# Graph attention's weighted sum: zeros written in 25 pieces, one wait of VectorE's step left out

## The chip, the cores and the metric

The kernel runs on one NeuronCore of a Trainium2 chip. The metric is the time of the whole program on the device in microseconds, and lower is better. It is one long program of many phases; the change touches one of them, the graph attention of the second layer.

## What is computed

The reference is a two-layer network on a graph of 6250 nodes with 256 features. Each layer adds a graph convolution, an attention-like mix and an expert network to the features. The part that matters here is the second layer's graph step, an attention over the edges in 8 heads of 32 features:

```python
x_proj = (x @ W).reshape(n, H, D)
alpha_src = jnp.einsum('nhd,hd->nh', x_proj, a_src)
alpha_dst = jnp.einsum('nhd,hd->nh', x_proj, a_dst)
row, col = (edge_index[0], edge_index[1])
e = alpha_src[row] + alpha_dst[col]
m = jax.ops.segment_max(e, col, num_segments=n)
e_exp = jnp.exp(e - m[col])
s = jax.ops.segment_sum(e_exp, col, num_segments=n)
att = e_exp / (s[col] + 1e-16)
out = jax.ops.segment_sum(att[:, :, None] * x_proj[row], col, num_segments=n)
```

The edges are sorted by their target node, so that 128 edges in a row fall into one window of 128 nodes.

## The kernel before, in words

`graph1_phase` (from L2532) handles the edges in 880 steps of 128 edges. A step needs the projected rows of its 128 source nodes (fetched by GpSimd), a 128x128 one-hot matrix of the targets (made by ScalarE), and one matmul on TensorE that adds the weighted rows up by target. Sixteen steps (`U` is 16) are a **turn**; there are 55 turns, counted here from 0 to 54. What each engine does in a turn:

- **GpSimd (POOL)**, `gathers`: 16 indirect DMAs (L2625), one for a step, into `ring`. The ring has room for three turns (`RINGS` is 3). A quarter of a ring is written again only when VectorE has weighted the four steps that lay there.
- **VectorE (DVE)**, `turn` (from L2763): per step one `weigh` (L2750 and L2751: gathered rows times the step's weights, into one of four buffers `weighted`) and, two steps later, one `add` (L2758 to L2760: the matmul's result from PSUM added to the window's sum in `XN`). Between them stand the small operations of the next turn's softmax weights (`runs`, `ends`, `chain`, `rescaled`, `carried`, `argument`, `diagonal`). The last two adds of a turn stand behind its last weigh. At the start of each turn the engine's sequencer loads four registers that say which windows the steps belong to (L211, a helper); until they are loaded the turn's first weigh isn't issued.
- **ScalarE (ACT)**: two operations per step for the one-hot matrix (L2836, L2840), and in step 2 `scores` (L2817), which reads what GpSimd has gathered for the **next** turn and waits for all of it.
- **TensorE (PE)**: per step one f32 matmul of 264 columns (L2910, two passes in the records), and in step 1 a transpose of the next turn's scores (L2883), for which the later matmuls stand in line.

Each engine runs its own instructions strictly in order. On VectorE three turns, one for each ring, are written out one after the other and make the body of a loop (`Fori`, L2800) that runs 18 times; turn 54 stands behind it. The loop's branch goes back 17 times. So VectorE's turns come in the order first (turns 0, 3, 6 and so on), second, third, branch back, first again. ScalarE has a loop of the same kind (L2868). Ahead of its loop VectorE zeroes `XN` with one memset over 13200 columns (L2639), makes some constants and does the first turn's softmax part.

The waits are counters: `s_pa` counts matmuls, `s_acc` adds, `s_pr` weighs. In the listings of the order below the engine's counters have names of earlier phases that share the same semaphore: `s_go_11391` is `s_pa`, `s_b1_637` is `s_acc`, `s_w_12934` is `s_wt` (the turn's weights are there), `s_tp_12930` is `s_fm`, `s_mn_12929` is `s_rs`.

Of the kernel before, what the change touches and what calls it, by code (L numbers as in the profile page):

```python
# [17 lines left out]
T = 50  # L18
# [12 lines left out]
AW = GW + 4  # L31
# [5 lines left out]
def cut(buf, at, *dims):  # L37

    whole = buf[tuple([slice(None)] * len(buf.shape))]
    return bass.AP(whole.tensor, whole.offset + at, [list(whole.ap[0]), *[list(d) for d in dims]])  # L40
# [161 lines left out]
U = 2 * BATCH  # L202
# [2329 lines left out]
def graph1_phase(nc, g):  # L2532
# [7 lines left out]
    with phase(nc, names, ["s_rows", "s_n0", "s_n1", "s_n2"]) as (held, sems):  # L2540
# [53 lines left out]
        def fin(k):  # L2594
            return k + 1 + U
# [4 lines left out]
        with nc.Block() as block:  # L2600
# [34 lines left out]
            def _(dve):  # L2635
                dve.sem_inc(s_pr, RINGS * U)
                dve.sem_inc(s_acc, U)
                dve.sem_inc(s_arg, RINGS)
                dve.memset(cut(g.XN, 0, [1, T * AW]), 0.0).then_inc(s_z, 1)  # L2639
                dve.memset(RB[:, U:U + 1], NEG)  # L2640
                dve.memset(SB[:, RINGS - 1, U:U + 1], NEG)
                dve.memset(cut(PN, 3 * P, [3 * P + 1, RINGS]), 0.0)
# [103 lines left out]
                                             op1=ALU.mult).then_inc(s_rs, 1)  # L2746

                def weigh(i, b, j):
                    k = i * U + j
                    dve.wait_ge(s_pa, fin(k - 4))  # L2750
                    dve.tensor_tensor(out=PR[:, j % 4, :].rearrange("p (h d) -> p h d", d=HW1),  # L2751
                                      in0=cut(RG, (b * U + j) * XW, [HW1, H], [1, HW1]),
                                      in1=cut(WT, b * P + j, [U, H], [0, HW1]), op=ALU.mult).then_inc(s_pr, 1)
# [9 lines left out]
                def turn(i, b, n):  # L2763

                    nb = (b + 1) % RINGS
                    packs = turn_windows(nc, g, i, mybir.EngineType.DVE)
                    dve.wait_ge(s_wt, i + 1)
                    for j in range(U):
                        weigh(i, b, j)
                        if j == 1:  # L2770
                            scale(i, packs)
                            dve.wait_ge(s_rs, i + 1)
                        if j >= 2:
                            add(i, j - 2, packs)
                        if n is None:
                            continue
                        if j == 2:
                            runs(i + 1, nb, n)
                        if j == 4:
                            ends(i + 1)  # L2780
                        if j == 6:
                            chain(i + 1, nb)
                        if j == 7:
                            rescaled(i + 1)
                        if j == 9:
                            carried(i + 1)
                            argument(i + 1, nb)
                        if j == 10:
                            diagonal(i + 1)
                    for j in (U - 2, U - 1):  # L2790
                        add(i, j, packs)
# [280 lines left out]
```

## Time and profile before

| | |
|---|---|
| median of 3 runs | 5437.14 us |
| lowest and highest | 5421.52 and 5447.06 us |
| the profiled execution's own time | 5432.89 us |
| its span, from first to last instruction | 5431.1 us |
| mean granted TensorE clock | 0.789 |

The profile is one execution. Its rows name an engine, the line, what is written and read, a count, the busy time and the mean duration in ns; behind a bar stands the time in which the engine was idle just before these instructions, and what ended most of that. "issue" means that the profile shows nothing that the engine waited for: its sequencer was busy with instructions that do no work on data, or had none to run. DMA queue q14 carries instructions to the engines' sequencers, not data. The graph step of the second layer lies between 3269 and 4465 us of the span.

### The profile page before, as it was taken

Reading aid. Unit: us, or ns where it says so; the run is one execution under the profiler, and the core shown is the slowest. Engines: PE = TensorE matmul, PEld = TensorE weight load, DVE = VectorE, ACT = ScalarE, POOL = GpSimd, SP = SyncE. Lnnn points to the kernel's source line nnn. Section 1 sums busy time; section 2 is a strip of 40 time slices with the busy share of each in tenths; the row PEclk is TensorE's granted clock in tenths of the full one; section 3 lists DMA queues with packets and bytes.
Section 4 is the critical chain, followed back from the end, with each engine's and each line's share of the span. In section 5 each row is a group of like instructions: output and inputs, shape, how many; then the busy total and the mean of one; then the engine's idle time right before and its main releaser. Section 6 shows DMA issues by size and latency. Waiting matters only on the chain. (4 is left out here: it accounts for less than half of the span.)

```text
span 5431.1 us, 86827 instructions
## 1 busy us (share of the span) xinstructions
PE 3664.3 (67%) x14954; PEld 2292.5 (42%) x14955; DVE 3365.2 (62%) x8775; ACT 1713.2 (32%) x5347; POOL 2865.8 (53%) x2394
## 2 busy tenths in 40 slices
PE   0677667677899999550865995666766764049990
PEld 0333322222677777440643563333433434026660
DVE  4555567676999999651445556777777776024443
ACT  1233344343233223110002434555555551001110
POOL 1655488688788888113013326777777731510006
PEclk9888788788999999855558996777677775579995
DMA  8465577677677677705223104444444420431114
GB/s 281 90 109 103 103 120 118 97 117 99 107 107 104 102 102 99 212 30 173 89 86 129 41 18 111 118 120 117 115 115 116 116 61 2 178 134 63 62 57 143
DMA packets 425013, 578.86 MB, mean 107 GB/s; under 512 B 65828, under 2 KB 361083, under 8 KB 422260
## 3 DMA queue, kind: packets, MB, share of 16 engines
q0 software_dynamic: 184000, 280.60, 30.2%
q1 hardware_dynamic: 211176, 245.10, 14.9%
q10 hardware_dynamic: 29664, 51.54, 2.5%
q14 instruction: 149, 1.22, 0.1%
q8 instruction: 24, 0.39, 0.0%
HBM read 321.80 MB, written 256.05 MB: 106 GB/s over the span
## 5 line engine op out<-in xcount | busy, mean ns | idle before, releaser
L355 POOL DMA_INDIRECT agg<-rows,idx x880 | 1524.2, 1732 | 494.9 <-ACT rows L333 266.7
L2625 POOL DMA_INDIRECT ring<-projected,ix x880 | 866.0, 984 | 349.1 <-issue 235.6
L2910 PE MATMUL pa<-weighted,one_hot 128*128 128x264 f32 x1760 | 755.3, 556 | 337.7 <-DVE weighted L2751 326.4
L368 PE MATMUL pr<-XN,mt 128*128 x1760 | 670.1, 470 | 21.2 <-ACT rows L333 0.4
L2910 PEld LDWEIGHTS pa<-weighted,one_hot 128*128 128x128 f32 x1760 | 389.1, 256 | 603.6 <-issue 319.2
L1964 POOL DMA_INDIRECT y_in<-expert_out,expert_row x150 | 143.7, 958 | 857.6 <-PEq L1957 809.1
L339 ACT ACTIVATE mt<-pm 128x128 f32<-128x128 f32 x880 | 242.0, 275 | 754.6 <-PE pm L377 743.3
L2751 DVE TENSOR_TENSOR weighted<-ring,step_weight 128x264 f32<-128x264 f32 x880 | 365.5, 420 | 134.4 <-issue 126.2
L333 ACT ACTIVATE rows<-pr 128x260 f32<-128x260 f32 x880 | 341.0, 387 | 306.4 <-PE pr L368 280.2
L2840 ACT ACTIVATE one_hot<-distance,ones 128x128 f32<-128x128 f32 x880 | 353.4, 402 | 249.2 <-PE pa L2910 228.8
L2760 DVE TENSOR_TENSOR XN<-pa,XN 128x264 f32 x880 | 376.5, 428 | 83.1 <-PE pa L2910 58.0
L1095 PE MATMUL py<-z,WS 128*128 128x256 f32 x1700 | 399.7, 379 | 0.2 <-DVE z L1000 0.2
L368 PEld LDWEIGHTS pr<-XN,mt 128*128 128x128 f32 x1760 | 301.3, 214 | 126.3 <-issue 98.9
L377 PE MATMUL pm<-same_src,one_hot 128*128 128x128 bf16 x880 | 205.5, 233 | 206.2 <-ACT mt L339 147.7
L1095 PEld LDWEIGHTS py<-z,WS 128*128 128x128 f32 x1700 | 322.9, 190 | 45.4 <-DVE z L1000 0.6
L2836 ACT ACTIVATE distance<-iota,step_rel 128x128 f32<-128x128 f32 x880 | 341.4, 388 | 1.8
L1795 ACT ACTIVATE ha<-hb 128x512 f32<-128x512 f32 (+1 forms) x190 | 89.1, 469 | 796.9 <-DVE hb L1830 793.4
L1900 PE MATMUL ph<-XN,xt 128*128 x760 | 280.5, 529 | 31.2 <-issue 26.3
L915 PE MATMUL acc<-z,v 128*32 128x288 f32 (+1 forms) x1600 | 180.2, 531 | 166.5 <-DVE z L862 166.4
L1890 PE MATMUL px<-ident,xi 128*128 128x128 f32 x380 | 76.5, 338 | 304.4 <-DMA xi<-expert_in 304.4
L1922 PE MATMUL py<-w,ht 128*128 (+1 forms) x1028 | 280.5, 426 | 0.8 <-DVE ht L1854 0.8
L377 PEld LDWEIGHTS pm<-same_src,one_hot 128*128 128x128 bf16 x880 | 86.5, 98 | 445.6 <-issue 411.6
(379 smaller groups left out, 6249.2 us busy)
## 6 DMA issues: line engine op xcount, KB each, us to landing
src_rows<-srows SPq DMA_DIRECT2D x110, 512.0 KB
agg<-WS ACTq DMA_DIRECT2D x16, 1625.0 KB, 27.3
agg_in<-agg SPq DMA_DIRECT2D x40, 650.0 KB, 7.1
xi<-expert_in SPq DMA_DIRECT2D x190, 128.0 KB, 2.1
expert_out<-yo ACTq DMA_DIRECT2D x190, 128.0 KB, 1.7
expert_in<-zeros SPq DMA_DIRECT2D x47, 512.0 KB, 5.2
agg<-rows,idx POOLq DMA_INDIRECT x880
ring<-projected,ix POOLq DMA_INDIRECT x880
```

Of the source, the lines that this page charges most:

```text
L333: act.activation(self.R[:, j % BATCH, :], self.pr[:, j % 2, 0:GW], ACT.Copy).then_inc(self.s_rc, 1)
L355: pool.indirect_dma_start(out=self.g.agg[a][:, :], out_offset=bass.IndirectOffsetOnAxis(ap=self.IDX[:, h, j:j + 1], axis=0), in_=self.R[:, ...
L368: pe.matmul(self.pr[:, j % 2, 0:GW], self.MT[:, j % 4, :], cut(self.g.XN, at * GW, [1, GW]), start=True, stop=True).then_inc(self.s_r, 1)
L377: pe.matmul(self.pm[:, 0:P], self.OH[:, j // BATCH, j % BATCH, :], self.S[:, j // BATCH, j % BATCH, :], start=True, stop=True).then_inc(se ...
L1095: last = pe.matmul(py[:, q, 0:M], g.WS[:, q, f, :], Z[:, f, :], start=False, stop=f == PAIRS - 1)
L1900: last = pe.matmul(ph[:, u, 0:HID], XT[:, u, c * P:(c + 1) * P], cut(g.XN, e * HID + W1 + c * NE * HID, [1, HID]), start=c == 0, stop=c == 1)
L2625: pool.indirect_dma_start(out=RG[:, b, j, :], out_offset=None, in_=flat(g.xp, 0, [XW, NP], [1, XW]), in_offset=bass.IndirectOffsetOnAxis(a ...
L2751: dve.tensor_tensor(out=PR[:, j % 4, :].rearrange("p (h d) -> p h d", d=HW1), in0=cut(RG, (b * U + j) * XW, [HW1, H], [1, HW1]), in1=cut(W ...
L2760: dve.tensor_tensor(out=cut(g.XN, at * AW, [1, AW]), in0=pa[:, j % 4, 0:AW], in1=cut(g.XN, at * AW, [1, AW]), op=ALU.add).then_inc(s_acc, 1)
L2836: act.activation(DF[:, j % 4, :], g.iota[:, :], ACT.Abs, bias=cut(g.rel, k, [1, 1]), scale=-1.0).then_inc(s_df, 1)
L2840: act.activation(OH[:, j % 4, :], DF[:, j % 4, :], ACT.Relu, bias=g.ones[:, 0:1], scale=-1.0).then_inc(s_oh, 1)
L2910: pe.matmul(pa[:, j % 4, 0:AW], OH[:, j % 4, :], PR[:, j % 4, :], start=True, stop=True).then_inc(s_pa, 1)
```

## The change

The memset is cut into 25 pieces of two tiles each (528 columns; together the same 13200), of which the last one raises `s_z`. In `weigh` the wait for the matmul of four steps before is left out. It is implied by others: from step 3 of a turn on, VectorE has already waited for a later matmul in the add just before, and in the first steps of a turn it has done all adds of the turn before.

```diff
@@ -2636,7 +2636,9 @@
                 dve.sem_inc(s_pr, RINGS * U)
                 dve.sem_inc(s_acc, U)
                 dve.sem_inc(s_arg, RINGS)
-                dve.memset(cut(g.XN, 0, [1, T * AW]), 0.0).then_inc(s_z, 1)
+                for t in range(0, T, 2):
+                    last = dve.memset(cut(g.XN, t * AW, [1, 2 * AW]), 0.0)
+                last.then_inc(s_z, 1)
                 dve.memset(RB[:, U:U + 1], NEG)
@@ -2746,8 +2748,6 @@
                 def weigh(i, b, j):
-                    k = i * U + j
-                    dve.wait_ge(s_pa, fin(k - 4))
                     dve.tensor_tensor(out=PR[:, j % 4, :].rearrange("p (h d) -> p h d", d=HW1),
```

The order of VectorE at the start of the phase, ahead of its loop, before:

```order
L2639 MEMSET XN 128x13200
L2640 MEMSET state_after 8x1
L2641 MEMSET state_before 8x1
L2642 MEMSET penalty_in 128x3
L2643 MEMSET other_run 8x897
```

and now:

```order
L2640 MEMSET XN 128x528 x25
L2642 MEMSET state_after 8x1
L2643 MEMSET state_before 8x1
L2644 MEMSET penalty_in 128x3
L2645 MEMSET other_run 8x897
```

All that follows on VectorE lies 24 instructions later in its program. Nothing else moves there.

The order of VectorE at the start of the loop's body (L2800 is the loop, L211 the loading of registers; L2751 is the weigh, L2760 the add), before:

```order
L2800 ISA
L211 TENSOR_LOAD step_windows
L211 ISA x8
L2767 REGISTER_ALU
L2750 ISA [waits s_w_12934]
L2751 TENSOR_TENSOR weighted<-ring,step_weight 128x264 [waits s_go_11391]
L2750 REGISTER_ALU
L2751 TENSOR_TENSOR weighted<-ring,step_weight 128x264 [waits s_go_11391]
L2743 REGISTER_ALU [waits s_tp_12930]
L2745 ISA [waits s_b1_637]
L2745 SCALAR_TENSOR_TENSOR XN<-fm,XN 128x264
L2750 REGISTER_ALU [waits s_mn_12929]
```

and now:

```order
L2800 ISA
L211 TENSOR_LOAD step_windows
L211 ISA x8
L2767 REGISTER_ALU
L2751 TENSOR_TENSOR weighted<-ring,step_weight 128x264 [waits s_w_12934]
L2751 TENSOR_TENSOR weighted<-ring,step_weight 128x264
L2745 ISA [waits s_tp_12930]
L2747 ISA [waits s_b1_637]
L2747 SCALAR_TENSOR_TENSOR XN<-fm,XN 128x264
L2751 TENSOR_TENSOR weighted<-ring,step_weight 128x264 [waits s_mn_12929]
```

Three register instructions of each turn are gone, those that worked out the value for the wait in steps 0 to 2. From step 3 on the value was at hand, the wait was a field of the weigh itself, and no instruction goes.

Counted in the built program with all instructions (the listing above leaves waits that stand alone out), the loop's body has 372 before and 363 now. Six of them (L2725) write an accumulator that the trace shows as an instruction of its own, so that the engine runs 378 and 369. No other engine's program changes.

## Rows read from the trace of the kernel before

**Rows 1.** The page: the instructions' DMA queue (packets, MB, share); two costly groups.

```profile
q14 instruction: 149, 1.22, 0.1%
...
L2625 POOL DMA_INDIRECT ring<-projected,ix x880 | 866.0, 984 | 349.1 <-issue 235.6
L2910 PE MATMUL pa<-weighted,one_hot 128*128 128x264 f32 x1760 | 755.3, 556 | 337.7 <-DVE weighted L2751 326.4
```

**Rows 2.** VectorE's line L2751: what ended its idle time (us, times).

```profile
  issue: 126.2, 54
```

**Rows 3.** Timeline, VectorE, second turn to third: start, duration, line, what, [idle before].

```profile
3648.49 0.78 DVE L2751 TENSOR_TENSOR weighted<-ring,step_weight 128x264 f32<-128x264 f32 x2 [1.31 <-issue]
```

**Rows 4.** Timeline, VectorE and TensorE, third turn to first, over the branch back.

```profile
3622.56 0.43 DVE L2760 TENSOR_TENSOR XN<-pa,XN 128x264 f32 x1 [0.40 <-PE pa L2910]
3627.55 0.78 DVE L2751 TENSOR_TENSOR weighted<-ring,step_weight 128x264 f32<-128x264 f32 x2 [4.55 <-issue]
...
3628.11 1.24 PE L2910 MATMUL pa<-weighted,one_hot 128*128 128x264 f32 x2 [5.76 <-DVE weighted L2751]
```

**Rows 5.** DMA, queue q14, stretches 3623.1 to 3648.49 and 3331 to 4452.

```profile
q14 instruction: 3, 0.02, 0.3%
...
q14 instruction: 90, 0.74, 0.2%
```

**Rows 6.** DMA, queue q14, the 0.3 us from 3623.7 and those from 3650.3.

```profile
q14 instruction: 1, 0.01, 11.2%
...
q14 instruction: 1, 0.01, 6.4%
```

**Rows 7.** Timelines over other branches back: VectorE's loop L482, ScalarE's loop L2868.

```profile
354.91 0.69 DVE L557 TENSOR_REDUCE ss<-sq 128x16 f32<-128x512 f32 x1 [0.43 <-issue]
...
3619.53 0.40 ACT L2840 ACTIVATE one_hot<-distance,ones 128x128 f32<-128x128 f32 x1
3620.04 0.40 ACT L2836 ACTIVATE distance<-iota,step_rel 128x128 f32<-128x128 f32 x1
```

**Rows 8.** Windows 3330.07 to 3864.91, 3627.55 to 3648.49, 4432.43 to 4451.50: length, busy (count), granted clock.

```profile
3330.07:3864.91 534.84, 372.44 (x1008) 210.25 (x1008) 402.60 (x1360) 313.88 (x936) 408.08 (x416) 0.74 0.44 118
...
3627.55:3648.49 20.94, 16.97 (x40) 10.18 (x40) 16.11 (x55) 12.36 (x37) 16.07 (x17) 0.58 0.44 118
...
4432.43:4451.50 19.07, 12.75 (x40) 6.65 (x40) 15.75 (x54) 11.88 (x35) 0.00 (x0) 0.91 0.00 0
```

**Rows 9.** Start of turn 1: last gather of turn 2, first weigh, scores of turn 2.

```profile
3330.07 0.95 POOL L2625 DMA_INDIRECT ring<-projected,ix  x1 [0.30 <-issue]
...
3331.39 0.43 DVE L2751 TENSOR_TENSOR weighted<-ring,step_weight 128x264 f32<-128x264 f32 x1 [1.30 <-issue]
...
3333.04 0.42 ACT L2817 ACTIVATE scores<-ring 128x128 f32<-128x128 f32 x1 [3.00 <-DMA ring<-projected,ix]
```

**Rows 10.** Near the phase's end: the last gather, the first weigh of turn 53.

```profile
4416.93 1.03 POOL L2625 DMA_INDIRECT ring<-projected,ix  x1 [0.30 <-issue]
...
4432.43 0.43 DVE L2751 TENSOR_TENSOR weighted<-ring,step_weight 128x264 f32<-128x264 f32 x1 [1.32 <-issue]
```

**Rows 11.** Around the start of turn 3: last gather of turn 4, first weigh.

```profile
3371.42 0.95 POOL L2625 DMA_INDIRECT ring<-projected,ix  x1 [0.30 <-issue]
...
3375.33 0.43 DVE L2751 TENSOR_TENSOR weighted<-ring,step_weight 128x264 f32<-128x264 f32 x1 [4.40 <-issue]
```

**Rows 12.** POOL's waits from 3865 to 4418: us, times, longest.

```profile
POOL ring L2625 <- DVE weighted L2751: 28.1, 54, 2.6
```

**Rows 13.** VectorE's sequencer at L2750: operation, count, ns least/median/most, first and last start.

```profile
L2750 DVEq ALU_OP  x144: 40/40/40, 3299.9 to 4433.6; - x144
```

**Rows 14.** Timeline of VectorE and ScalarE at the start of the phase.

```profile
3272.14 11.06 DVE L2639 MEMSET XN<- 128x13200 f32 x1 [6.02 <-issue]
...
3293.77 0.42 DVE L2679 TENSOR_TENSOR_SCAN max_before<-penalty_in,st 128x128 f32<-128x128 f32 x1 [3.07 <-PE st L2883]
...
3312.61 0.41 ACT L2817 ACTIVATE scores<-ring 128x128 f32<-128x128 f32 x1 [10.89 <-DMA ring<-projected,ix]
```

## Prediction

> **What bounds the kernel now.** The page shows that the gathers and the weighted matmul are the two costliest groups of the whole program [rows 1]; both belong to the phase that the change touches, which runs from 3269 to 4465 us. So I read its turns. Within a turn TensorE sets the pace: the adds wait for its matmuls. At the end of a turn this turns round. The last add stands ahead of the next turn's first weigh on VectorE, behind it come register loads, and TensorE has nothing to do until the weigh is done. That gap is 1.31 us from the second turn of the loop's body to the third [rows 3], but 4.55 us from the third to the first, where the loop branches back; TensorE idles 5.76 us there [rows 4]. All 54 boundaries together cost 126.2 us of "issue" [rows 2]. With 1.31 us for each, 55.5 us are left for the 17 branches back: **3.26 us extra for a branch back**.
>
> What the extra is, the instruction queue shows: five packets come in a round of three turns. Three come at the branch back and just behind it, one in the second turn, one in the third [rows 5]; 90 in the stretch of 17 rounds, where 17 times 5 is 85. The one in the second turn starts within 0.3 us of 3650.3, 1.9 us behind that turn's first weigh at 3648.49 [rows 3, 6]; the one in the third starts by 3672.6, 3.1 us behind its first weigh at 3669.34, which in the order of the program is about 128 instructions further (a turn has 126). So a packet carries about 128 instructions, the loop of 378 touches four such blocks, and one more is fetched ahead when the fourth is entered. Five do not seem to fit: the first is gone when the branch wants it. The Trainium skill (Vector Engine (DVE) Microarchitecture Reference, section 1.2) states 64 bytes for an instruction, which would be 128 in the 8.2 KB that a packet has on the page; the trace agrees.
>
> Where fewer blocks are touched, the branch back is cheap. VectorE's loop at L482 has 219 instructions; its branch back shows 0.43 us of idle time, with no packet in the queue from 354.4 to 548.8, its second and third pass. ScalarE's loop L2868 has 296 instructions in this very phase, and over its branch back the operations start 0.51 us apart, 0.1 us more than usual [rows 7]. Its fetches would be packets of the same queue, and a round has no more than VectorE's five.
>
> **The second bound** stands close behind. GpSimd's gathers take 984 ns on the mean, and 0.30 us lie between them. From 3330.07 to 3864.91 it made 416 gathers, 26 turns, in 534.84 us: **20.57 us per turn**, with hardly a wait [rows 8]. In turn 1 its last gather for turn 2 starts 1.3 us ahead of the turn's first weigh, and scores waits 3.00 us for the landing [rows 9]: there GpSimd is the bound. Later it runs ahead, since VectorE and TensorE need 21.17 us per turn (4432.43 less 3331.39, over 52 turns [rows 9, 10]), and waits for them: up to 2.6 us, from 3865 us on [rows 12]. Its lead at turn 53 is 15.5 us [rows 10].
>
> **The change, part by part.**
>
> *The place of the loop.* The packet in the second turn is asked for about 1.2 us before it shows (at the branch back the first one starts by 3624.0, and the last add ahead of the branch at 3622.56 [rows 4, 6]), so about at the turn's scale operation, instruction 140 to 143 of the loop. Block borders therefore lie 12 to 15 instructions into the loop, and every 128 from there. The 24 new instructions ahead put the loop's start 9 to 12 behind a border. It now runs 369, so it ends at 378 to 381 of 384: three blocks, with the one fetched ahead four, as ScalarE's and L482's loops have. A miss of 3.26 us becomes a branch like L482's with 0.43 us: 2.8 us, 17 times: **47.9 us** of VectorE's and TensorE's way.
>
> *The wait.* The wait itself never held anything, since the adds ahead had waited for more. Of the three register instructions per turn one stood right ahead of the first weigh, where the sequencer is what everybody waits for: such an instruction takes 0.04 us [rows 13], and with the step to the next I take 0.09. 54 times 0.09 is 4.7 us; the other two lie beside the engine's work and cost nothing. If that is wrong, it is 0 or three times as much, 14 us.
>
> *The memset.* It shows 11.06 us, behind 6.02 us without work [rows 14]. In 25 pieces it costs the same plus 24 starts; 0.06 us each, I estimate, as VectorE's short gaps elsewhere: 1.4 us. Before the first scan the engine waits 3.07 us for TensorE, which covers that, and later the scores of turn 1 wait 10.89 us for their gathers [rows 14], which covers more. So nothing is seen of it. The bounds: 0, and all 25 pieces held for a gather's pitch of 1.25 us, 31 us, of which about 14 are covered.
>
> *What is late next.* VectorE and TensorE alone would go from 21.17 to (1101.04 - 47.9 - 4.7) / 52 = 20.16 us per turn. GpSimd needs 20.57 and has no lead to live on at turn 1. So it becomes the bound through all turns, and the phase ends by its pace. Its last gather for turn 2 starts at 3330.07, that for turn 54, 52 turns later, at 3330.07 + 1069.7 = 4399.7, where now it starts at 4416.93. Turn 53's first weigh comes 1.3 us later if GpSimd binds sharply; since turns of low clock take longer than 20.57 (20.94 at 0.58, 19.07 at 0.91 [rows 8]), some lag builds up, as in turn 3, where the weigh comes 3.9 us behind [rows 11]. I take that: 4403.6 instead of 4432.43. Turns 53 and 54 need no more gathers and run as before. **28.8 us less**; what follows the phase starts behind a barrier and just moves. By the profile's own time 5432.9 gives 5404.1; the median of the runs shown is 4.2 us higher, so 5437.1 - 28.8 = **5408 us**.
>
> The gain of VectorE's and TensorE's way, 52.6 us, is cut nearly in half. The bounds of this case: pace of 20.4 to 20.7 and lag of 1.3 to 10 give 40 down to 16 us, so 5397 to 5421.
>
> **The rivals.**
>
> *The misses stay.* The Trainium skill (Runtime: NRT & Kernel Launch, Instruction fetch mechanics) tells of pages of 256 instructions, of which two are held while the next is fetched; a branch out of that window stalls. As a mechanism of this kernel: the loop lies in two such pages, entering the second fetches a third, and the first is gone at the branch. Against it stand the two loops of rows 7, which come back without a stall though they too cross borders. If it holds here, only the 4.7 us of the register instructions come: 5432. The same time comes if my border is off by so much that four blocks remain. Chance 0.09.
>
> *Slower: the loop's tail hangs over.* Three instructions to spare are few. If the border lies just ahead of the loop's branch, the block behind is entered right before the branch, and its successor is asked for at that moment. Fetches follow each other at some 2.5 us (of the three at the branch back, the others start within 0.3 us of 3626.3 and 3628.7), so the wanted first block waits for one more: 3.26 becomes 5.8 us, 17 times 2.5 is 42 us more, less the 4.7: 5475. It decides at a miscount of 3 to 6 instructions. Chance 0.04.
>
> *The clock stays low.* If TensorE's granted clock falls to the lower of its two levels (1.2 GHz) for nearly all turns, as in turn 15 (0.58 over 20.94 us [rows 8]), each turn takes 20.94 - 0.09 + 0.43 / 3 = 20.99, and 52 turns 1092 instead of 1101 us: 10 us, 5427. For it: the clock in the stretch of 26 turns is only 0.74. Against it: the turn at 0.58 follows a long gap and the one at 0.91 a short one [rows 4, 8, 10], and gaps only get shorter. Chance 0.06.
>
> *GpSimd doesn't bind.* If its pace were faster with fewer disturbances (undisturbed ones of 0.95 us [rows 9 to 11] would give 16 x 1.25 = 20.0 us), the whole 52.6 us show, and some 9 more if turns behind the branch get the clock of the others: 5375 to 5384. Chance 0.04, since 26 turns without waits say 20.57.
>
> **How the numbers follow.** The forecast case has 0.77 and spans 5397 to 5421. A difference under 0.5% (27 us here) can hardly be told from none: the border lies at 5410, in the middle of that case. Half of it, 0.41, and the 0.04 of the last rival are faster by more; 0.36 of it, the misses that stay and the low clock are within: 0.51; slower 0.04. The range leaves out the slower rival and the one without GpSimd's bound, and reaches to the times of those in which little happens: 5394 to 5434.
>
> **What would show it.** In the profile after: the "issue" time ahead of L2751 at some 75 us instead of 126, with about 1.7 us at the branch back; some 64 packets in q14 instead of 149; scores waiting for gathers in most turns and not in 11; GpSimd without waits over 0.3 us for VectorE's weighs; TensorE's idle time in step 1 of a turn. If q14 keeps its 149 packets, the placing failed. If it falls and the time falls by 50 us, GpSimd's pace was misread. If the waits of scores don't grow and the time stays, look at the clock.

## The result, and the profile after

The changed kernel takes **5408.07 us** (median of 5 runs, 5405.85 to 5412.55) against 5437.14 us for the kernel before: a ratio of 0.9949, 95% interval 0.9929 to 0.9968. The profiled execution took 5405.85 us, with a span of 5404.1 us. The forecast was 5408 in a range of 5394 to 5434. How much of that is merit is seen term by term below: some of the terms missed in opposite directions.

The page of the changed kernel; first the instructions' queue (packets, MB, share), then the groups of [rows 1] and the weighs:

```profile
q14 instruction: 64, 0.52, 0.0%
...
L2625 POOL DMA_INDIRECT ring<-projected,ix x880 | 858.1, 975 | 335.6 <-issue 252.3
L2910 PE MATMUL pa<-weighted,one_hot 128*128 128x264 f32 x1760 | 767.6, 559 | 259.7 <-DVE weighted L2751 239.6
...
L2751 DVE TENSOR_TENSOR weighted<-ring,step_weight 128x264 f32<-128x264 f32 x880 | 364.4, 419 | 79.3 <-issue 76.1
```

149 packets have become 64, and the "issue" time ahead of the weighs fell from 126.2 us [rows 2] to 76.1. In the stretch of the loop the queue is nearly still, with 7 packets where [rows 5] had 90 (the DMA view, 3331 to 4438):

```profile
q14 instruction: 7, 0.06, 0.0%
```

The branch back, in the timelines of VectorE and of TensorE. These rows answer [rows 4]: 4.55 us have become 1.67, and TensorE's idle time fell from 5.76 to 3.35 us.

```profile
3681.47 0.43 DVE L2760 TENSOR_TENSOR XN<-pa,XN 128x264 f32 x1 [0.28 <-DVE XN L2760]
3683.57 0.78 DVE L2751 TENSOR_TENSOR weighted<-ring,step_weight 128x264 f32<-128x264 f32 x2 [1.67 <-issue]
```

```profile
3684.13 1.24 PE L2910 MATMUL pa<-weighted,one_hot 128*128 128x264 f32 x2 [3.35 <-DVE weighted L2751]
```

Who is late now? The waits from 3375 to 4360 us (us in all, times, longest), of ScalarE, of VectorE and of GpSimd:

```profile
ACT scores L2817 <- DMA ring<-projected,ix: 185.8, 48, 4.0
```

```profile
DVE max_before L2681 <- PE st L2883: 69.7, 48, 2.0
```

```profile
POOL ring L2625 <- issue: 220.6, 723, 0.3
POOL ring L2625 <- DVE weighted L2751: 14.3, 47, 0.3
```

In each of the 48 turns of this stretch scores waits for the gathers, and the softmax chain behind it (`max_before` is its first operation on VectorE) waits in each too; GpSimd never waits longer than 0.3 us. GpSimd has become the bound, as forecast.

The same 48 turns, 3 to 50, in the windows view: length; busy time (count) of PE, PEld, DVE, ACT and POOL; granted clock; DMA share; GB/s. First the kernel before, then the changed one:

```profile
3375.33:4392.54 1017.21, 715.27 (x1920) 404.73 (x1920) 767.10 (x2593) 595.23 (x1779) 768.13 (x780) 0.73 0.43 117
```

```profile
3376.47:4359.59 983.12, 727.66 (x1920) 379.91 (x1920) 763.49 (x2592) 599.04 (x1776) 748.81 (x769) 0.73 0.43 118
```

34.1 us less in 16 rounds of three turns: 63.58 us for a round have become 61.45, at the same mean clock.

### The profile page after: what moved, and what is told of

Read it like the earlier page. It is cut to its first block and busy times, and to the rows that moved or that the text cites. A ratio compares the mean times of both kernels' runs of the same rounds, so it can differ in the third digit from the quotient of the medians.

```text
span 5404.1 us, 86685 instructions
## 1 busy us (share of the span) xinstructions
PE 3675.0 (68%) x14952; PEld 2265.2 (42%) x14955; DVE 3345.9 (62%) x8799; ACT 1717.0 (32%) x5347; POOL 2858.0 (53%) x2394
## 5 line engine op out<-in xcount | busy, mean ns | idle before, releaser
L2910 PE MATMUL pa<-weighted,one_hot 128*128 128x264 f32 x1760 | 767.6, 559 | 259.7 <-DVE weighted L2751 239.6
L2910 PEld LDWEIGHTS pa<-weighted,one_hot 128*128 128x128 f32 x1760 | 376.8, 252 | 539.0 <-issue 257.4
L2751 DVE TENSOR_TENSOR weighted<-ring,step_weight 128x264 f32<-128x264 f32 x880 | 364.4, 419 | 79.3 <-issue 76.1
L2760 DVE TENSOR_TENSOR XN<-pa,XN 128x264 f32 x880 | 376.9, 428 | 49.8 <-DVE XN L2760 31.8
```

What stands on the lines that cost most here:

```text
L2760: dve.tensor_tensor(out=cut(g.XN, at * AW, [1, AW]), in0=pa[:, j % 4, 0:AW], in1=cut(g.XN, at * AW, [1, AW]), op=ALU.add).then_inc(s_acc, 1)
L2910: pe.matmul(pa[:, j % 4, 0:AW], OH[:, j % 4, :], PR[:, j % 4, :], start=True, stop=True).then_inc(s_pa, 1)
```

## The experiments

A time or a ratio below is against runs of the kernel before on the same chip in the same hour, whose medians were 5430.5 us (the two edits alone, the wait from step 3 on, 6 later), 5437.4 (9 later, 12 earlier, the gathers cut) and 5435.1 (TensorE's columns cut). "Gap" is VectorE's idle time ahead of the first weigh behind the branch back. The edits shown are against the changed kernel; where the same cut was made in the kernel before too, the text says so. They are cut to the lines that matter.

### The two edits, one at a time

**Pieces alone**, with the wait of every step kept. The loop begins where the changed kernel's does, and is 9 instructions longer.

```diff
                 def weigh(i, b, j):
+                    k = i * U + j
+                    dve.wait_ge(s_pa, fin(k - 4))
```

> Only the 25 memset pieces; the wait in each weigh stays, so the loop keeps its 378 instructions and starts at the changed kernel's place, 9 to 12 behind a block's border. It then ends at 387 to 390: its last 3 to 6 instructions hang over into a fourth block. Theory of the blocks: the branch back misses again, as in the kernel before; q14 shows 149 packets or more. If the block behind is asked for right before the branch, the wanted one comes a fetch later: the gap before the first weigh grows from 4.55 to about 7 us, and the time to about 5475 us (17 times 2.5 us on top of 5437). If nothing stands in line, about 5437. Rival, that the gain came from the memset pieces or from elsewhere and not from the loop fitting: 5408 to 5415.

5448.09 us (5439.03 to 5455.93), ratio 1.0027 (1.0014 to 1.0040): slower than before, by the misses that became dearer. The page's queue, and VectorE's timeline over a branch back:

```profile
q14 instruction: 149, 1.22, 0.1%
```

```profile
3698.45 0.43 DVE L2762 TENSOR_TENSOR XN<-pa,XN 128x264 f32 x1 [0.63 <-DVE XN L2762]
3704.13 0.78 DVE L2753 TENSOR_TENSOR weighted<-ring,step_weight 128x264 f32<-128x264 f32 x2 [5.25 <-issue]
```

The mean gap is 5.33 us against 4.56 before: 0.77 us more, 17 times, 13 us (the page's issue time ahead of all weighs rose by as much, from 126.2 to 139.0). The time rose by about 15 by the ratio, where 38 were expected for this case. So the rival with the tail over the border exists, but at a price of 0.77 us and not 2.5. Half of this change, the memset cut up, is a loss by itself.

**No wait alone**, the memset in one piece: the loop starts at the old place and is 9 instructions shorter.

```diff
-                for t in range(0, T, 2):
-                    last = dve.memset(cut(g.XN, t * AW, [1, 2 * AW]), 0.0)
-                last.then_inc(s_z, 1)
+                dve.memset(cut(g.XN, 0, [1, T * AW]), 0.0).then_inc(s_z, 1)
```

> Only the wait of the weigh left out, the memset in one piece: the loop has 369 instructions but starts 12 to 15 ahead of a border, so that it touches four blocks. Theory of the blocks: misses stay (4.5 us before each first weigh behind the branch back, 149 packets), and only the register instructions are saved: 5432 to 5437 us. Rival, that the wait itself held VectorE or TensorE: well under 5430, with fewer idle microseconds of TensorE within turns.

5431.1 us (5420.75 to 5440.75), ratio 0.9992 (0.9979 to 1.0005): no difference that can be told. The queue keeps its 149 packets, and the mean gap its 4.55 us. The gaps without a branch are 1.22 us and not 1.31, so the register instruction ahead of the first weigh was worth the 0.09 us that the forecast gave it.

**The wait kept from step 3 on**, in the changed kernel. Here it is part of the weigh's own instruction and needs no register instruction of its own ahead, so the loop has the same 369 instructions.

```diff
                 def weigh(i, b, j):
+                    k = i * U + j
+                    if j >= 3:
+                        dve.wait_ge(s_pa, fin(k - 4))
```

> The changed kernel with the wait put back in steps 3 to 15, where it costs no instruction of its own: the loop has the same 369 instructions at the same place. Theory: the wait never ends last, so the time is that of the changed kernel, 5408 us within 3, and 64 packets. Rival, that waiting for it costs in itself: 13 waits of 0.02 to 0.09 us in 55 turns, 15 to 60 us where VectorE's sequencer is the bound, so 5415 or more.

5407.63 us (5402.27 to 5411.23), ratio 0.9946 (0.9929 to 0.9962), 64 packets: as the changed kernel, and the issue time ahead of the weighs is the same 76.1 us. So nothing is seen of a wait for a count long reached. (Where the gathers bind, as here, a small cost on VectorE could hide; but the kernel before, where they do not, was no faster without any of these waits.) What counted were the instructions that the wait brought with it, and they by their place. **Neither edit alone gains; together they do**, since only both bring the loop into three blocks. (By the border found below, a loop of 378 would fit too if it began 0 to 6 instructions behind it. That wasn't tried.)

### Where the border is

The changed kernel with its loop moved, by more pieces of the memset or by fewer: 6 later, 9 later, 12 earlier. The loop itself is untouched.

```diff
-                for t in range(0, T, 2):
-                    last = dve.memset(cut(g.XN, t * AW, [1, 2 * AW]), 0.0)
+                for c in range(6):
+                    dve.memset(cut(g.XN, c * 48, [1, 48]), 0.0)
+                dve.memset(cut(g.XN, 6 * 48, [1, 2 * AW - 6 * 48]), 0.0)
+                for t in range(2, T, 2):
+                    last = dve.memset(cut(g.XN, t * AW, [1, 2 * AW]), 0.0)
```

> The changed kernel with 6 more memset pieces ahead (the same columns in all), so that the loop starts and ends 6 instructions later: 384 to 387 behind the border, and three blocks hold 384. Theory: the branch or the instructions right before it lie over the border, misses are back, about 149 packets, and the time is at least that of before, about 5435 us, up to 5475 if the wanted block waits for another fetch. Rival, that my border is off by over 3 instructions: 64 packets and 5408 us.

5403.42 us (one run), 64 packets, a gap of 1.63 us: it still fits. VectorE's timeline over a branch back:

```profile
3677.81 0.43 DVE L2763 TENSOR_TENSOR XN<-pa,XN 128x264 f32 x1 [0.28 <-DVE XN L2763]
3679.87 0.78 DVE L2754 TENSOR_TENSOR weighted<-ring,step_weight 128x264 f32<-128x264 f32 x2 [1.63 <-issue]
```

The expectation was that it would miss, so it was wrong. The next one has `range(9)` in place of `range(6)`:

> The changed kernel with VectorE's loop 9 instructions later (nine more pieces of the memset). The loop with the wait of each step kept ended 9 instructions behind the changed one's end and did not fit; the one 6 later fits. So the end of the third 128-instruction block lies between: this one ends at the same place as the one that did not fit. Theory: four blocks again, 149 packets on the instruction queue, 5430 to 5445 us. Rival (what counts is the loop's length, 378 running instructions against 369, not its place): 64 packets, 5402 to 5412 us.

5438.76 us (one run), 149 packets, as expected, and a mean gap of 5.20 us. Between 6 and 9 instructions later the misses are back, with no other change. And 12 earlier:

```diff
-                for t in range(0, T, 2):
-                    last = dve.memset(cut(g.XN, t * AW, [1, 2 * AW]), 0.0)
+                for t, m in [(0, 26)] + [(t, 2) for t in range(26, T, 2)]:
+                    last = dve.memset(cut(g.XN, t * AW, [1, m * AW]), 0.0)
```

> The changed kernel with the loop 12 instructions earlier (twelve pieces of the memset joined into one). By the block end found between 6 and 9 behind the changed loop's end, three blocks of 128 = 384 begin 6 to 9 ahead of its start (369 + 6 to 9 = 375 to 378), so a start 12 earlier lies in the block before and the loop touches four: 149 packets, 5428 to 5440 us. Rival (a block more is held than three, or place does not matter): 64 packets, 5402 to 5412 us.

The misses are back here too (149 packets), but at 5463.36 us (one run) and not 5428 to 5440 they cost more than anywhere else. The gap is 6.00 us in this timeline, 6.31 in the mean:

```profile
3701.49 0.43 DVE L2760 TENSOR_TENSOR XN<-pa,XN 128x264 f32 x1 [0.28 <-DVE XN L2760]
3707.92 0.78 DVE L2751 TENSOR_TENSOR weighted<-ring,step_weight 128x264 f32<-128x264 f32 x2 [6.00 <-issue]
```

The records of VectorE's sequencer and the packets of queue q14 over the same branch back say why (start in us, what, duration in ns):

```
3701.583  COMPARE_BRANCH   68
3702.602  packet          354
3704.416  register work    85   1st instruction of the loop
3704.536  TENSOR_LOAD     346   2nd
3704.916  register work   201   3rd
3705.075  packet          492
3706.932  SEQ_ASSERT       36   from here on as usual
```

In the changed kernel the step from the third of these instructions to the next takes 0.23 us, here it takes 2.02. So the block ends behind the loop's third instruction, and the next block comes late as well: the engine waits twice. This fixes the border to the instruction. The changed loop starts 12 later, **9 behind a border**, and its 369 instructions end at 378 of 384. Moved 6 later it ends at 384, exactly full; moved 9 later, or with the 9 instructions of the wait, it hangs over by 3. The kernel before starts 15 ahead of that border.

A second trace of the borders agrees. In the changed kernel the gaps into the second turn are 1.21 us and those into the third 1.34. The sequencer's records show the 0.12 us in one step, from the loop's 247th instruction to its 248th: 9 + 247 = 256, the second border. The loop moved 6 later has 1.22 us there. With the loop 12 earlier the gap into the second turn is 1.59 us, and the step that is longer, by 0.39 us, is that behind the 131st instruction: 131 - 3 = 128. So entering a block costs something even where no packet is waited for.

| loop | start, against the border | end, of 384 | blocks | mean gap | packets |
|---|---|---|---|---|---|
| before | 15 ahead | 363 | 4 | 4.56 us | 149 |
| no wait alone | 15 ahead | 354 | 4 | 4.55 us | 149 |
| 12 earlier | 3 ahead | 366 | 4 | 6.31 us | 149 |
| changed | 9 behind | 378 | 3 | 1.67 us | 64 |
| 6 later | 15 behind | 384 | 3 | 1.63 us | 64 |
| 9 later | 18 behind | 387 | 4 | 5.20 us | 149 |
| pieces alone | 9 behind | 387 | 4 | 5.33 us | 149 |

### What covers the other half of the gain

VectorE's way lost 17 waits of about 2.9 us, but the program gained some 29 us. The forecast put the rest down to the gathers. To see it, cut the gathers, in the kernel before and in the changed one. From turn 3 on the last of each four is left out, `scores` waits for fewer, and the steps without a gather weigh rows that lie in the ring from earlier, so the sums are other numbers:

```diff
-                def gathers(i, b):
+                def gathers(i, b, skip=1):
...
-                        for j in range(x * QB, (x + 1) * QB):
+                        for j in range(x * QB, (x + 1) * QB - skip):
...
-                with pool.Fori(0, ROUNDS) as r:
+                for b in range(RINGS):
+                    gathers(b, b, 0)
+                with pool.Fori(0, ROUNDS - 1) as r:
```

> The kernel before with a quarter of the gathers left out: from turn 3 on the last row of each quarter is not fetched, so those steps weigh rows that the buffer holds from three turns earlier (the part of the computation that is changed). Loop and place of VectorE's loop as before. GpSimd then needs 12 x 1.25 = 15.0 us for a turn in place of 20.0. Theory: in the kernel before the gathers bind nothing but the first turns, VectorE's loop with its waits for code does: 5427 to 5438 us, same as before within 0.3%, 149 packets on the instruction queue. Rival: the gathers hold the loop of the kernel before as well (also through their transfers): 5415 us or less.

> The changed kernel with the same quarter of the gathers left out. Theory: GpSimd's 20.48 us a turn is what holds the changed loop; without it the turn falls to what VectorE and TensorE need, 20.16 us or a little under, over 52 turns 16 us or more, and the last turns but one lose the 4.1 us that they waited: 5375 to 5388 us, 64 packets on the instruction queue, the last gather of a turn 3 us or more ahead of its use. Rival: something else (TensorE at its granted clock, ScalarE's one-hot matrices) holds the turn at 20.5 us: 5403 to 5411 us, as the changed kernel.

Before with the cut: 5460.29 us (5445.99 to 5463.76), ratio 1.0034 (1.0020 to 1.0049). Changed with the cut: 5399.66 us (5394.59 to 5400.68), ratio 0.9917 (0.9888 to 0.9945). Both miss what was expected: less work made the first one slower, and the second gained 8 us where 20 or more were expected. The windows of the same 48 turns, first of before, then of the changed kernel, both with the cut:

```profile
3387.79:4425.61 1037.82, 746.34 (x1920) 428.73 (x1920) 771.33 (x2592) 593.91 (x1776) 581.27 (x578) 0.68 0.32 87
```

```profile
3379.23:4362.07 982.84, 728.49 (x1920) 422.33 (x1920) 772.04 (x2592) 593.95 (x1776) 585.37 (x580) 0.70 0.34 92
```

The gathers no longer bind: GpSimd is busy 585 of 983 us. VectorE now waits most for TensorE, 67.9 us where it was 12.8 us in the changed kernel (VectorE's waits of the changed kernel with the cut, 3375 to 4360 us):

```profile
DVE XN L2762 <- PE pa L2912: 67.9, 126, 1.2
```

Yet 48 turns take 982.84 us, as with all gathers (983.12). The granted clock was lower, 0.70 against 0.73, and 0.68 against 0.73 in the kernel before. Why it falls when GpSimd works less is not shown; TensorE's instructions are the same. In the kernel before TensorE was busy for 31 us more at it, which goes with the longer time. So the turn has a second floor at nearly the same height, TensorE at the clock it is granted. To take that away too, half of TensorE's columns were left out, in both kernels, with all gathers and with the cut gathers. (Eight matmuls ahead of TensorE's loop, not shown, fill the half that is no longer written.)

```diff
-                        pe.matmul(pa[:, j % 4, 0:AW], OH[:, j % 4, :], PR[:, j % 4, :], start=True,
+                        pe.matmul(pa[:, j % 4, 0:AW // 2], OH[:, j % 4, :], PR[:, j % 4, 0:AW // 2], start=True,
```

> The kernel before with half of TensorE's work in each step left out: the product of one-hot matrix and weighted rows is formed for 132 of its 264 columns only (the other half of the sums stays at what was there at the start). All gathers are there. TensorE then waits for nothing that VectorE needs, so VectorE needs about 19.05 us for a turn (17.73 + 1.32, the turns of before at a clock of 0.90) and 3 x 19.05 + 3.2 = 60.4 us for three; GpSimd needs 3 x 20.48 = 61.4. Theory (GpSimd's gathers are a floor of 20.5 us a turn whatever else is taken away): they bind the loop with its misses too: 5400 to 5415 us. Rival (the gathers only follow VectorE): 60.4 us for three turns or less, 5385 to 5395 us.

> The changed kernel with the same half of TensorE's work left out, all gathers there. Theory: GpSimd's 20.48 us a turn is a floor of its own, so nothing is gained against the changed kernel: 5396 to 5410 us, and within 0.2% of the same cut of the kernel before, that is, the misses cost nothing where the gathers bind. Rival (TensorE at its granted clock is what holds the changed loop): the turn falls towards VectorE's 19.2 us, 5340 to 5360 us.

> The kernel before with both cuts: a quarter of the gathers and half of TensorE's columns left out. Only VectorE can bind: 60.4 us for three turns, against 62.5 in the kernel before over 17 rounds less the turns at the end: 5385 to 5400 us. Beside it h_after_thin gives the whole price of the waits for code: 17 x 2.8 + 54 x 0.09 = 52 us between the two.

> The changed kernel with both cuts. Theory (the quarter of the gathers alone brought 7 us and not 20 because TensorE at a lower granted clock, 0.69 against 0.72, then held the loop at the same 20.48 us): with both away the turn falls to VectorE's own 19.1 to 19.4 us, 5330 to 5350 us, some 52 us under h_before_thin. Rival (something else holds the changed loop at 20.5 us: ScalarE's one-hot matrices, or a loop pace of VectorE itself): 5390 us or more.

| medians, us | before | changed | difference |
|---|---|---|---|
| all work | 5437.1 | 5408.1 | -29.1 |
| a quarter of the gathers out | 5460.3 | 5399.7 | -60.6 |
| half of TensorE's columns out | 5428.2 | 5435.5 | +7.2 |
| both out | 5379.5 | 5327.1 | -52.4 |

With both out only VectorE binds, and the waits for code show at their full price: **52.4 us**. The forecast had worked out 52.6 for VectorE's and TensorE's way (47.9 and 4.7), and some 52 were expected of this pair. Both times came out lower than expected, 5379.5 for 5385 to 5400 and 5327.1 for 5330 to 5350. The windows of turns 3 to 50, before and changed, both with both cuts:

```profile
3389.16:4344.82 955.66, 605.02 (x1920) 439.51 (x1920) 762.53 (x2592) 593.99 (x1776) 577.65 (x579) 0.50 0.36 95
```

```profile
3376.33:4284.58 908.25, 597.90 (x1920) 439.56 (x1920) 761.14 (x2593) 593.92 (x1776) 579.21 (x581) 0.50 0.38 100
```

47.4 us in 16 rounds is 2.96 a round, for 2.83 + 3 x 0.09 = 3.10 by the forecast's terms.

With only TensorE's half out, the gathers bind both kernels (in neither does GpSimd wait longer than 0.3 us), and the misses cost nothing: that part of the expectation held. Its level did not: 5400 to 5415 and 5396 to 5410 were expected, and the rivals' 5385 to 5395 and 5340 to 5360 were further off still. The page's row for the gathers, before and changed, and the windows of the changed kernel with this cut:

```profile
L2625 POOL DMA_INDIRECT ring<-projected,ix x880 | 876.7, 996 | 335.0 <-issue 256.0
```

```profile
L2625 POOL DMA_INDIRECT ring<-projected,ix x880 | 884.8, 1005 | 335.3 <-issue 261.2
```

```profile
3387.03:4394.31 1007.28, 619.82 (x1920) 442.98 (x1920) 765.85 (x2592) 599.00 (x1776) 773.25 (x769) 0.50 0.43 116
```

A gather takes 1005 ns here and 975 in the changed kernel, sixteen times a turn 0.5 us: 20.98 us for a turn and not 20.48. That gathers are a floor by themselves is also seen without any cut. The loop moved 6 later was granted a clock of 0.79 and not 0.73, TensorE was busy for 42 us less, and the 48 turns took the same time:

```profile
3373.17:4356.53 983.36, 685.82 (x1920) 356.87 (x1920) 762.76 (x2592) 599.13 (x1776) 749.54 (x768) 0.79 0.43 118
```

## Why the prediction was right, and where it was lucky

**The place of the loop: right.** The border was estimated 12 to 15 instructions into the old loop; it lies at 15. Three blocks are held together with the one fetched ahead, the loop of 369 fits, and the gap at the branch back is 1.67 us. What left the gap at the branch back, 2.90 us with the register instruction, was put at 2.92. (17 times 2.83 is 48.1 and not 47.9, a slip that changes nothing.) The rival in which the loop lies in pages of 256 instructions, two of them held (the Trainium skill, Runtime: NRT & Kernel Launch, Instruction fetch mechanics), fell: packets are 8192 bytes, and the loop comes back without any, while the same loop 9 instructions later or 12 earlier does not. That leaves at most 20 places in a row where it fits; three blocks of 128 give 384 - 369 + 1 = 16, two pages of 256 would give 144.

**The register instructions and the wait: right.** 0.09 us a turn, and nothing seen for the wait. In the third turns the changed kernel does not show the 0.09: the border at their start takes it back (1.34 us, where it was 1.32).

**The memset: right in what is seen of it.** From the first gather to turn 0's first weigh it took 29.5 us before and 29.8 now; at turn 1's first weigh the difference is 0.1 us. But the pieces take 2.8 us more than the one memset's 11.06, twice the 1.4 of the forecast:

```profile
3273.74 13.87 DVE L2640 MEMSET XN<- 128x528 f32 x25 [3.39 <-PEq L80]
```

They also began 2.6 us earlier against the first gather, and that covered it, not only the waits that the forecast named. Why they began earlier is not shown.

**GpSimd as the new bound: right for the changed kernel.** In the profile it binds every turn, and its pace was the same at a clock of 0.73 and of 0.79. But "the whole 52.6 us show" if GpSimd doesn't bind was wrong: with the gathers cut the changed kernel took 5399.7, and that rival's 5375 to 5384 left out that TensorE would be granted less. 20.16 us a turn for VectorE and TensorE took before's clock for given; with the gathers cut they need 20.48.

**The sum.** In the profiles, first gather to last add went from 1194.8 us (3270.35 to 4465.14) to 1162.5 (3274.58 to 4437.12): 32.3 us less, where 28.8 were forecast. The phases ahead took 4.2 us more in that execution and those behind 1.0 more, so the span shows 27.0. The terms that were mis-sized:

| term | forecast | measured | effect |
|---|---|---|---|
| start, first gather to the last gather for turn 2 | 59.7 us | 60.3 | +0.6 |
| GpSimd's pace, 52 turns | 20.57 us | 20.48 | -4.7 |
| lag of turn 53's first weigh behind the last gather | 3.9 us | 0.3 | -3.6 |
| turn 53 | 19.07 us | 23.16 | +4.1 |
| turn 54 | 13.64 us | 13.76 | +0.1 |

The step that failed is "turns 53 and 54 need no more gathers and run as before". Turn 53 makes no gathers, but its scores need turn 54's, which had just been issued. The last gather, and the scores, which waited 5.17 us for it:

```profile
4399.88 0.95 POOL L2625 DMA_INDIRECT ring<-projected,ix  x1 [0.30 <-issue]
```

```profile
4404.04 0.42 ACT L2817 ACTIVATE scores<-ring 128x128 f32<-128x128 f32 x1 [5.17 <-DMA ring<-projected,ix]
```

VectorE's longer waits in turn 53, first of the kernel before (4432.43 to 4451.50), then of the changed one (4400.20 to 4423.36):

```profile
DVE max_before L2679 <- PE st L2883: 0.8, 1, 0.8
```

```profile
DVE max_before L2681 <- PE st L2883: 2.7, 1, 2.7
DVE XN L2760 <- PE pa L2910: 1.8, 3, 1.1
DVE state_before L2699 <- PE cc L2888: 0.5, 1, 0.5
```

The late scores account for 2.4 us of the 4.1, by `max_before` and `state_before`. The other 1.8 are adds that waited for TensorE's matmuls, at a granted clock of 0.72 in this turn and 0.91 before; how far the late scores are behind that too is open. The profile of before had told a part of it: turn 1 is such a turn [rows 9] and took 20.81 us, not 19.07. The lag was the other side of the same mistake: when every turn waits for its scores, none falls behind. The net of all is 3.5 us too little forecast; in this execution the other phases, 5.2 us longer, gave it back. So luck has two parts: the terms of the table, up to 4.7 us each, cancel in large part, and that the median meets 5408 within 0.1 us says little where the runs of the kernel before spread over 26 us.

**The slower rival** had the right place (pieces alone, and 9 later) and the wrong price. It took the 2.5 us between packets for the queue's pitch. In the traces of these two kernels two packets come at the branch back, the wanted one 0.3 to 1.3 us behind the other, so 2.5 us is not the queue's pitch; it fits a next block that is asked for only when the engine has run into the one before. In the kernel before the wanted code runs 1.80 to 1.95 us after its packet starts (median 1.84); with two packets at once it is up to 2.6 us (median 2.5 and 2.4), and where they come 0.3 us apart the wanted packet takes 0.9 us, for 0.3 to 0.55 in the kernel before.

**The low clock** did not come: 0.73 in both.

## What to carry to other kernels

Count the instructions of a hot loop, sequencer instructions too, and look at the instruction queue: packets that come once a round mean that the loop doesn't fit. Then the loop's place in the program counts as much as its length, and an innocent edit far ahead can move the time by tens of microseconds either way (5403 to 5463 us here, by 18 small memsets, with one run of each), so two versions should not be judged by one placing. And a gain on one engine is cut by whoever is next: here two more floors stood at the same height (61.4 us for three turns), and only with both taken away did the full 52 us appear.

## What the runs showed of the hardware

- VectorE's code came in blocks of 8192 bytes, 128 instructions. A loop of 369, begun 15 behind a border, so that it ended exactly on one, ran without a fetch; 3 instructions over, and all 17 branches back missed. Entering a block that was already there took 0.12 us in one place and 0.39 in another.
- What a miss costs depends on where the wanted code lies in its block: 2.8 to 2.9 us with 15 instructions left in it, 3.6 with over 100 left and the loop's tail over a border, 4.7 with 3 left, since then two blocks are waited for (gaps of the table less the 1.22 or 1.31 us of a turn without a branch, and 0.43 for the branch). At one and the same place the mean gap was 4.56 us in the kernel before, 4.78 with its gathers cut and 4.90 with its columns cut.
- Halving TensorE's columns brought its granted clock down, to 0.50, the lower of its two levels (1.2 GHz), in all 48 turns. A matmul of 132 columns took 428 ns in the median, one of 264 columns 386 at the least in the changed kernel. Half the columns took TensorE's busy time over 48 turns only from 727.66 to 619.82 us.
- A gather takes 950 ns mostly, but at certain places of the turn more: in the changed kernel the fourth 1090 ns and the ninth 1125 on the mean, with half of TensorE's columns the eighth 1247. What holds them is open. With the gathers as the floor, this is worth up to 0.5 us a turn, 25 us in the phase, by an estimate (20.48 us less 16 times 1.25).
- Why the granted clock fell from 0.73 to 0.68 and 0.70 with a quarter of the gathers out is open too. With it the kernel before was slower with less to do.
